# Masking the candidates of a top-k search: one VectorE instruction replaced by a ScalarE Relu and a GpSimd subtraction

### What does this kernel compute?

```python
def _L1_attn_ref(x, Wq, bq, Wk, bk, Wv, bv, Wo, bo, Wd, bd, Wg, bg, Wgp, bgp):
    H = 8
    SPARSITY = 0.1
    B, S, D = x.shape
    Dh = D // H
    scale = Dh ** (-0.5)
    k = max(int(S * SPARSITY), 1)
    ...
    scores = jnp.einsum('bhqd,bhkd->bhqk', Q, K) * scale
    thr = jax.lax.top_k(scores, k)[0][..., k - 1:k]
    masked = jnp.where(scores >= thr, scores, -jnp.inf)
    probs = jax.nn.softmax(masked, axis=-1)
    attn = jnp.einsum('bhqk,bhkd->bhqd', probs, V)
    ...

x = L0_attn_x
x = x + _L0_attn_ref(_layernorm(x, axis=-1), ...)
x = x + _L0_ffn_ref(_layernorm(x, axis=-1), ...)
x = x + _L1_attn_ref(_layernorm(x, axis=-1), ...)
x = x + _L1_ffn_ref(_layernorm(x, axis=-1), ...)
```

### What does the change do?

The mask becomes a penalty. Right after the copy of a score tile, ScalarE computes Relu(2^80 * (score - bound)) from the same PSUM tile into a bf16 tile `far`, which is zero up to the bound and huge above it, and makes the second count from that tile as well; GpSimd subtracts `far` from the copy into `work`, and VectorE starts with the eight largest. TensorE no longer makes the scores again for the second count. `work` grows from two tiles to four in a new SBUF tensor. The first counts are spread three steps to a pair of ranked tiles, where first and second counts together took four. All five `ORDER` lists are new; of them only GpSimd's is shown.

```diff
--- before.py
+++ after.py
@@ -38,6 +38,7 @@
 TOPK = max(int(S * 0.1), 1)
 ROUNDS = -(-TOPK // 8)
 RING = 8
+FAR = 2.0 ** 80
 WINDOW = 16
 AIM = TOPK - 0.5 - WINDOW / 2
 Z0 = 1.38
@@ -59,32 +60,29 @@
...
     "POOL": (
-        "p0 m2 m3 f1*2 p0 f1*2"),
+        "p0 m3 m2*19 f1 m2*3 f1 m2*5 f1 m2*2 p0 m2*4 f1"),
...
@@ -150,19 +148,17 @@
 def rank_steps():
 
 
-    def counts(r, g):
-
-        return [("count", r, i) for i in range(g * GRP, (g + 1) * GRP)] + [("next", r, g)] * (r == 0)
-
-    out, rest = [("first", 0, 0)] + counts(0, 0), []
-    for r in range(2):
-        for g in range(1 - r, TI // GRP):
-            rest += counts(r, g)
-    per = -(-len(rest) // (TI // 2))
+    def counts(g):
+
+        return [("count", 0, i) for i in range(g * GRP, (g + 1) * GRP)] + [("next", 0, g)]
+
+    out, rest = [("first", 0, 0)] + counts(0), []
+    for g in range(1, TI // GRP):
+        rest += counts(g)
     for i in range(0, TI, 2):
         out.append(("rank", 0, i))
-        out += rest[:per]
-        rest = rest[per:]
+        out += rest[:3]
+        rest = rest[3:]
     return out
 
 
@@ -236,6 +232,7 @@
             return [sb(f"{name}_{n}", shape, dt) for n in range(2)]
 
         back_arena = sb("back_arena", [128, 15360])
+        ranks = sb("ranks", [128, 2048])
         late_arena = sb("late_arena", [128, 1536])
 
         def late(i):
@@ -334,7 +331,8 @@
         k1s = k1tiles.rearrange("p (h t) -> p h t", h=H1)
         below = back_arena[:, 4096:4608].rearrange("p (i w) -> p i w", w=WINDOW)
         junk = back_arena[:, 4608:5120].bitcast(BF16).rearrange("p (w t) -> p w t", w=2)
-        work = back_arena[:, 5120:6144].rearrange("p (w t) -> p w t", w=2)
+        work = ranks[:, 0:2048].rearrange("p (w t) -> p w t", w=4)
+        far = back_arena[:, 5120:6144].bitcast(BF16).rearrange("p (w t) -> p w t", w=4)
         ranked = back_arena[:, 6144:8192].rearrange("p (w t) -> p w t", w=4)
         picked = back_arena[:, 6144:6656].rearrange("p (i w) -> p i w", w=WINDOW)
         probs1 = back_arena[:, 4096:8192].rearrange("p (w t) -> p w t", w=RING)
@@ -418,10 +416,11 @@
         var1_ready = signal("var1_ready")
         sdev_ready = signal("sdev_ready")
         trial_ready = signal("trial_ready", 1 + TI // GRP)
-        count_tile = signal("count_tile", 2 * TI)
+        count_tile = signal("count_tile", TI)
         counted = signal("counted", 2 * TI)
         rank_tile = signal("rank_tile", TI)
         rank_copied = signal("rank_copied", TI)
+        far_ready = signal("far_ready", TI)
         rank_masked = signal("rank_masked", TI)
         row_maxed = signal("row_maxed", TI // 2)
         rank_done = signal("rank_done", TI)
@@ -682,6 +681,16 @@
                 for t in range(NT):
                     pool.tensor_tensor(xsum[1][:, t, :], xres[0][:, t, :], bo1[:], ALU.add
                                        ).then_inc(xsum_ready[1].sem, xsum_ready[1].one())
+                for what, r, i in steps_rank:
+                    if what == "rank":
+                        for j in (i, i + 1):
+                            yield
+                            pool.wait_ge(rank_copied.sem, rank_copied.at(b, j + 1))
+                            pool.wait_ge(far_ready.sem, far_ready.at(b, j + 1))
+                            if j >= 4:
+                                pool.wait_ge(rank_done.sem, rank_done.at(b, j - 3))
+                            pool.tensor_tensor(work[:, j % 4, :], ranked[:, j % 4, :], far[:, j % 4, :], ALU.subtract
+                                               ).then_inc(rank_masked.sem, rank_masked.one())
                 yield
                 inverse_root(1, b, 0)
 
@@ -865,18 +874,18 @@
                     yield
                     if what == "count":
                         if i % GRP == 0:
-                            pe.wait_ge(trial_ready.sem, trial_ready.at(b, 1 + r * (1 + i // GRP)))
+                            pe.wait_ge(trial_ready.sem, trial_ready.at(b, 1))
                         if n % 2 in free:
                             pe.wait_ge(free[n % 2][0].sem, free[n % 2][1])
                         score_rows(i, 4 + n % 2).then_inc(count_tile.sem, count_tile.one())
-                        free[n % 2] = (counted, count_tile.count)
+                        free[n % 2] = (counted, count_tile.count + rank_tile.count)
                         n += 1
                     elif what == "rank":
                         for j in (i, i + 1):
                             if n % 2 in free:
                                 pe.wait_ge(free[n % 2][0].sem, free[n % 2][1])
                             score_rows(j, 4 + n % 2).then_inc(rank_tile.sem, rank_tile.one())
-                            free[n % 2] = (rank_copied, rank_tile.count)
+                            free[n % 2] = (counted, count_tile.count + rank_tile.count)
                             n += 1
                 yield
                 pe.wait_ge(odd_ready.sem, odd_ready.at(b, 1))
@@ -1118,7 +1127,15 @@
                                ).then_inc(ktok_ready.sem, ktok_ready.one())
 
             def mid(b):
-                seen = 0
+                seen = count_tiles = 0
+
+                def count(at, r, i):
+                    n = counted.count
+                    if n >= 2:
+                        act.wait_ge(counted.sem, n - 1)
+                    act.activation(junk[:, n % 2, :], bank(4 + at % 2), ACT.Sign, scale=(1.0, FAR)[r],
+                                   bias=ntrial[:, r, i:i + 1], accum_out=signs[:, r, i:i + 1]).then_inc(counted.sem, counted.one())
+
                 yield
                 act.wait_ge(full1_ready.sem, full1_ready.at(b, 3))
                 if b:
@@ -1129,15 +1146,14 @@
                 for what, r, i in steps_rank:
                     yield
                     if what == "count":
-                        n = counted.count
-                        act.wait_ge(trial_ready.sem, trial_ready.at(b, 1 + r * (1 + i // GRP)))
-                        act.wait_ge(count_tile.sem, n + 1)
-                        if n >= 2:
-                            act.wait_ge(counted.sem, n - 1)
-                        act.activation(junk[:, n % 2, :], bank(4 + seen % 2), ACT.Sign, bias=ntrial[:, r, i:i + 1],
-                                       accum_out=signs[:, r, i:i + 1]).then_inc(counted.sem, counted.one())
+                        n = count_tiles
+                        act.wait_ge(trial_ready.sem, trial_ready.at(b, 1))
+                        act.wait_ge(count_tile.sem, count_tile.at(b, n + 1))
+                        count(seen, 0, i)
+                        count_tiles += 1
                         seen += 1
                     elif what == "rank":
+                        act.wait_ge(trial_ready.sem, trial_ready.at(b, 2 + i // GRP))
                         for j in (i, i + 1):
                             n = rank_copied.count
                             act.wait_ge(rank_tile.sem, n + 1)
@@ -1146,6 +1162,9 @@
                                 act.wait_ge(row_maxed.sem, (n - 4) // 2 + 1)
                             act.activation(ranked[:, j % 4, :], bank(4 + seen % 2), ACT.Identity
                                            ).then_inc(rank_copied.sem, rank_copied.one())
+                            act.activation(far[:, j % 4, :], bank(4 + seen % 2), ACT.Relu, scale=FAR,
+                                           bias=ntrial[:, 1, j:j + 1]).then_inc(far_ready.sem, far_ready.one())
+                            count(seen, 1, j)
                             seen += 1
                 w = b * TI
                 for what, g, kt, i, to in steps1:
@@ -1395,7 +1414,7 @@
                     return x[:, g * GRP:(g + 1) * GRP]
 
                 def negate(r, part):
-                    dve.tensor_scalar(part(ntrial[:, r, :]), part(trial[:, r, :]), -1.0, None, ALU.mult
+                    dve.tensor_scalar(part(ntrial[:, r, :]), part(trial[:, r, :]), (-1.0, -FAR)[r], None, ALU.mult
                                       ).then_inc(trial_ready.sem, trial_ready.one())
                     dve.wait_ge(trial_ready.sem, trial_ready.count)
 
@@ -1427,23 +1446,16 @@
                                       ).then_inc(row_maxed.sem, row_maxed.one())
                     for j in pair:
                         yield
-                        if j >= 2:
-                            dve.wait_ge(rank_done.sem, rank_done.at(b, j - 1))
-                        dve.scalar_tensor_tensor(work[:, j % 2, :], ranked[:, j % 4, :], trial[:, 1, j:j + 1],
-                                                 ranked[:, j % 4, :], ALU.is_le, ALU.mult
-                                                 ).then_inc(rank_masked.sem, rank_masked.one())
+                        dve.wait_ge(rank_masked.sem, rank_masked.at(b, j + 1))
+                        used(j, dve.max(below[:, j, 0:8], work[:, j % 4, :]))
                     for j in pair:
                         yield
```

(21 more changed lines are left out.)

### What does the profiler show before the change?

One profiled execution on the slowest core, in us unless ns is written; L12 is line 12 of the kernel. 1 busy time (PEld: TensorE's weight loads), 2 busy tenths in 40 slices (PEclk: granted clock), 3 DMA queues, 4 the chain that ended last, 5 costly groups with the idle time before them and its releaser, 6 DMA issues. The chain is left out here.

```text
span 2364.1 us, 27232 instructions
## 1 busy us (share of the span) xinstructions
PE 1754.3 (74%) x8288; PEld 826.3 (35%) x8288; DVE 1877.4 (79%) x4281; ACT 1222.6 (52%) x2609; POOL 115.8 (5%) x146
## 2 busy tenths in 40 slices
PE   2564774878778787878778787878778786767658
PEld 1121121122642246222642256223643255215327
DVE  1535799799887988799887989899987988598662
ACT  1240773467625674467625673467625673466222
POOL 0001000100010000100010000100000000000000
PEclk8695885888879897897878898988877887768779
DMA  5424114010652036110552046100642022202103
GB/s 105 79 50 72 18 33 75 13 20 1 150 111 28 1 106 136 28 20 1 150 111 28 1 110 149 22 9 9 171 77 28 1 72 92 27 1 90 60 0 95
DMA packets 145924, 138.77 MB, mean 59 GB/s; under 512 B 13207, under 2 KB 129255, under 8 KB 145767
## 3 DMA queue, kind: packets, MB, share of 16 engines
q1 hardware_dynamic: 145774, 136.99, 27.0%
HBM read 115.39 MB, written 21.04 MB: 58 GB/s over the span
## 5 line engine op out<-in xcount | busy, mean ns | idle before, releaser
L1296 DVE TENSOR_REDUCE mx<-PS 128x1 f32<-128x512 f32 x512 | 337.3, 682 | 109.8 <-PE PS L763 107.7
L858 PE MATMUL PS<-back_arena 96*128 96x512 bf16 x768 | 318.5, 451 | 141.8 <-ACT back_arena L1137 94.9
L1137 ACT ACTIVATE back_arena<-PS,ntrial 128x512 bf16<-128x512 f32 x512 | 350.6, 696 | 95.3 <-PE PS L858 53.4
L1070 ACT ACTIVATE front_arena<-PS 128x512 f32<-128x512 f32 x512 | 290.9, 616 | 142.3 <-PE PS L775 139.1
L763 PE MATMUL PS<-front_arena 120*128 120x512 f16 x512 | 232.7, 467 | 84.6 <-DMA front_arena<-parts 57.2
L1157 ACT ACTIVATE back_arena<-PS 128x512 f32<-128x512 f32 x256 | 149.1, 597 | 274.6 <-PE PS L922 273.7
L1015 PE MATMUL PS<-xeT,w 128*128 128x128 f32 x1536 | 226.0, 301 | 30.0 <-DVE late_arena L1646 22.8
L775 PE MATMUL PS<-front_arena 121*128 121x512 f16 x512 | 206.7, 429 | 42.5 <-DVE mx L1296 25.2
L1545 DVE SCALAR_TENSOR_TENSOR back_arena<-PS,back_arena 128x512 f32<-128x512 f32 x256 | 167.6, 687 | 84.2 <-ACT back_arena L1157 83.5
L1015 PEld LDWEIGHTS PS<-xeT,w 128*128 128x128 f32 x1536 | 210.2, 212 | 53.6 <-DVE late_arena L1646 25.9
L858 PEld LDWEIGHTS PS<-back_arena 96*128 96x128 bf16 x768 | 75.7, 104 | 380.7 <-ACT back_arena L1137 204.0
(11 more groups left out here) (236 smaller groups left out, 2269.4 us busy)
## 6 DMA issues: line engine op xcount, KB each, us to landing
w<-in_L_ffn_w_kernel SPq DMA_DIRECT2D x128, 344.0 KB, 3.6
front_arena<-parts SPq DMA_DIRECT2D x48, 512.0 KB
wo<-in_L_ffn_wo_kernel SPq DMA_DIRECT2D x64, 320.0 KB, 4.1
parts<-front_arena SPq DMA_DIRECT2D x24, 768.0 KB, 5.3
back_arena<-parts SPq DMA_DIRECT2D x96, 128.0 KB, 6.3
front_arena<-parts SPq DMA_DIRECT2D x48, 128.0 KB
xin<-in_L_attn_x SPq DMA_DIRECT2D x8, 256.0 KB, 15.9
out<-xres SPq DMA_DIRECT2D x8, 256.0 KB, 3.6
```

What stands on the lines that cost most here:

```text
L858: return pe.matmul(bank(to), q1s[0:K1, h, qt * 128:(qt + 1) * 128], k1s[0:K1, h, :], start=True, stop=True)
L1070: act.activation(probs0[:, w % RING, :], bank(to[0]), ACT.Exp, scale=SCALE0).then_inc(prob0.sem, prob0.one())
L1137: act.activation(junk[:, n % 2, :], bank(4 + seen % 2), ACT.Sign, bias=ntrial[:, r, i:i + 1], accum_out=signs[:, r, i:i + 1]).then_inc(cou ...
L1296: dve.tensor_reduce(mx0[:, g:g + 1], bank(to[0]), AX.X, ALU.max).then_inc(tile_maxed.sem, tile_maxed.one())
```

### How fast was the old version?

| | |
|---|---|
| time, median of 3 runs | 2363.93 us (2360.43 to 2365.91) |
| time of the profiled execution | 2365.86 us |
| its span in the trace | 2364.1 us |
| VectorE (DVE) busy | 1877.4 us (79%) |
| TensorE (PE) busy | 1754.3 us (74%) |
| ScalarE (ACT) busy | 1222.6 us (52%) |
| GpSimd (POOL) busy | 115.8 us (5%) |
| mean granted TensorE clock | 0.827 |

### Faster or slower?

Run time went down by 0.88%.

The changed kernel takes 2340.39 us (median of 5 runs, 2335.74 to 2346.52) against 2361.44 us (5 runs), a ratio of 0.9912 with a 95% interval of 0.9891 to 0.9932: 21 us faster. The profiled execution took 2346.52 us, with a span of 2344.8 us and a mean granted clock of 0.842.

A forecast was written before the change was run, and what follows sets the result against it. The prediction took VectorE to bound the inner slices, with TensorE not far behind. All of VectorE's 182 us saving would give 2182 us; counting a bit over half, about 105 us, gave 2258 us, range 2175 to 2345.

The forecast's parts named there:

- VectorE bounds the search: Rank search and inner slices: VectorE busy 57.34 of 59 us and 256 to 261 of 295.5 us, TensorE next.
- 182 us of masking leave it: VectorE in the rank search: 256 masking instructions of 743 ns removed, 181.9 us, with no idle time before them.
- a bit over half of that is gained: Whole kernel: of the 182 us saved on VectorE, about 105 us were expected to shorten the run.
- the bank: Score tile's PSUM bank, one of two: held through three ScalarE passes, about 0.61 + 0.61 + 0.70 us, instead of one.
- the chain: Maximum search waits on ScalarE, GpSimd, VectorE; GpSimd's order ties subtractions to the next batch's small steps; no separate size.
- The subtraction adds about 325 us: GpSimd: 256 subtractions of 128x512 elements at 1271 ns each, on an engine busy 115.8 us so far.
- 115 us of score products leave TensorE: TensorE: 256 of the 768 score products of 451 ns removed, about 115 us.
- The strongest way to the other side: GpSimd's 325 us all exposed in front of VectorE, against the 182 saved: about 2507 us.

### Why the gain was a fifth of the one forecast

The prediction was 2258 us, 105 us faster; measured were 2340.4 us, 21 us faster. The direction was right, the size was not, and the time lies near the upper end of the range of 2175 to 2345.

**The main cause: GpSimd's subtraction, while it runs, holds up VectorE's instructions, and that gives back 74 us.** With the subtraction cut from 512 to 8 columns the kernel took 2266.3 us; with all 512 columns it took 2340.4, and about the same with the result written where nobody reads it and VectorE's search doesn't wait for it (2341.5). So the cost lies neither in the way through GpSimd nor in the wait for it, but in its running beside VectorE. VectorE's busy time shows it: 1715.1 us with 8 columns, 1778.5 with 512. The difference lies in tensor_scalar instructions between SBUF tiles and in an addition of two SBUF tiles: a tensor_scalar on 8 columns takes 157 ns alone and ran to 1077 ns beside a subtraction, ending with it. The 78 instructions that began during a subtraction were together 58 us longer than their like. These are steps on which others wait (bound, normalisation, combine tiles); idle time rose by a further 15.7 us from the one trace to the other, and that these steps feed others is the likely reason, which wasn't tried by itself. TensorE too was busy 40.1 us longer with 512 columns (1662.7 against 1622.6), at a mean granted clock of 0.842 against 0.858, though its work was the same; how much of the 74 us passes through that stays open.

Point by point:

- *"VectorE bounds the search, and 182 us of masking leave it; a bit over half of that is gained."* This step held. With the mask left on VectorE, without Relu and subtraction and all else as changed, the kernel took 2354.5 us; with the mask off VectorE, the Relu in and the subtraction cut to 8 columns, 2266.3: 88 us, 48% of 182. That the share came out near is in part luck, for it was a guess, and the reasons given for the lost half (the bank and the chain, below) didn't show. From the trace of the one kernel to that of the other VectorE's busy time falls by 163.7 us (1878.8 to 1715.1) and its idle time rises by 72.8. The 182 us were somewhat too many themselves: the masking records overlap with their neighbours, and 157.2 us of VectorE's busy time in the trace before are theirs alone.
- *"The subtraction adds about 325 us to an engine that was busy 115.8 us."* **This is the step that failed.** The size was right (304 us), but it was counted as time of GpSimd alone. The term missing from the sum was what it does to VectorE: 63 us of busy time and 74 us of the kernel's. Of the 88 us gained that leaves 14, from 2354.5 to 2340.4.
- *"The bank is held through three passes, and that costs part of the gain."* Not borne out. With the PSUM bank of a score tile freed after the first of ScalarE's three passes TensorE's wait for the counts fell from 125.9 to 43.7 us, and the kernel took 2348.7 us, no faster. That edit also made ScalarE 15.2 us busier and VectorE wait 15.3 us, so a gain of that size isn't ruled out.
- *"The chain ScalarE, GpSimd, VectorE and GpSimd's order of steps cost part of the gain."* Neither showed: with VectorE's wait for the subtraction taken away the kernel took 2341.5 us, and all 40 of GpSimd's small root steps (L645 and L673) found it idle.
- *"115 us of score products leave TensorE"*, counted as no gain of its own. 101 us left, and the kernel with shared score tile and new lists but the old mask ran at 0.999 (0.9971 to 1.001) of the time before. The two parts weren't separated; one may hide the other.
- *"The strongest way to the other side is a subtraction fully exposed, 2507 us."* No engine's idle time in the trace ended with a subtraction. The loss came through another engine's durations, which no count of exposed time would have found.

The Trainium skill bears on this on its page "SBUF — State Buffer", section "Who interferes with whom": it says that VectorE and GpSimd share one pair of SBUF ports, that VectorE takes it for a second SBUF input (against a GpSimd instruction that reads) and for tensor_scalar in its two-port modes, and that whoever comes second waits for the whole instruction. The traces agree: with GpSimd filling tiles with zeros, which reads nothing, in place of the subtraction (2296.4 us), the addition of two SBUF tiles was back at 692 ns (783 beside the subtractions in the mean) while the tensor_scalar of 128x512 stayed at 566 (427 undisturbed, 611 beside the subtractions in the mean), and the 8-column instruction ended 0.03 us after the subtraction. They agree on the order too: 14 subtractions that began during an addition took 1458 to 1664 ns, where the median of all 256 is 1157.

### What carries over to other kernels?

Before work moves from VectorE to GpSimd, list which of VectorE's instructions run in the same stretch and are tensor_scalar between SBUF tiles or have two SBUF inputs, and price each at up to one whole GpSimd instruction; here that took 74 of 88 us. A busy engine's saving isn't the kernel's: 164 us off VectorE were worth 88, since its idle time rose by 73. A test that shrinks the moved work to a few columns, beside one that keeps it in full with nobody waiting for it, tells contention from waiting in two runs.

### What did the runs show of the hardware?

- A VectorE tensor_scalar over 128x8 elements, 157 ns alone, took 1056 ns on average and up to 1077 when it began during a GpSimd subtraction of 128x512 (8 of 32), and each of the eight ended 0.03 us after the subtraction.
- It holds in both directions: subtractions that began during a VectorE addition of two 128x512 SBUF tiles took 1458 to 1664 ns (14 of 14; median of all 1157), and additions that began during a subtraction 1526 on average (7; otherwise 692).
- GpSimd's fills, which read nothing, held up tensor_scalar too (427 to 566 ns in the mean), but not the addition of two SBUF tiles: 692 ns in the mean, 691 for the only one that began during a fill, and the 19 fills that began during an addition kept their 951 or 952 ns.
- VectorE's max of eight and match-replace over 128x512 in SBUF were not held up by GpSimd: 675 ns for the replacement with and without the subtractions, and 679 ns for the 87 first maxima of eight (L1450) that began during a subtraction against 682 for the others.
